# Windowed attention: TensorE's work of a step regrouped, the two heads' products alternate, norms a step later

**Profiler page.** One profiled execution on the slowest core, in us unless ns is written; L12 is line 12 of the kernel. 1 busy time (PEld: TensorE's weight loads), 2 busy tenths in 40 slices (PEclk: granted clock), 3 DMA queues, 4 the chain that ended last, 5 costly groups with the idle time before them and its releaser, 6 DMA issues. The chain is left out here.

```text
span 1121.2 us, 17760 instructions; the slowest of 8 cores (1101.4 to 1121.2 us)
## 1 busy us (share of the span) xinstructions
PE 865.3 (77%) x6075; PEld 474.4 (42%) x6075; DVE 699.1 (62%) x1676; ACT 539.5 (48%) x1505; POOL 257.0 (23%) x294
## 2 busy tenths in 40 slices
PE   2500642885493999999799979989998997998997
PEld 1200520232220232322356655665565575566575
DVE  4499569796394787870374547635754763763763
ACT  2400220565200555558475637744763773773773
POOL 1900019100200000000044304520540540350330
PEclk9855755696755999999798989997998998998998
DMA  4000000400553000000051006202410610510210
GB/s 129 1 0 0 1 1 0 134 1 0 119 58 35 1 1 1 2 1 1 7 166 42 19 1 168 55 1 63 120 30 4 156 44 1 153 39 1 55 34 5
DMA packets 31581, 46.26 MB, mean 41 GB/s; under 512 B 6610, under 2 KB 26995, under 8 KB 30596
## 3 DMA queue, kind: packets, MB, share of 16 engines
q1 hardware_dynamic: 29460, 44.07, 16.4%
q10 hardware_dynamic: 1968, 1.05, 0.4%
q0 software_dynamic: 64, 0.01, 0.0%
HBM read 24.31 MB, written 2.10 MB: 24 GB/s over the span
## 5 line engine op out<-in xcount | busy, mean ns | idle before, releaser
L817 DVE TENSOR_REDUCE part_max<-psum 128x1 f32<-128x512 f32 (+3 forms) x256 | 147.3, 634 | 49.0 <-PE psum L714 41.9
L810 ACT ACTIVATE weights<-psum 128x936 f32<-128x936 f32 (+3 forms) x128 | 110.8, 884 | 130.4 <-PE psum L736 116.5
L1180 ACT ACTIVATE probs<-psum,neg_max,q_scale 128x86 f32<-128x86 f32 (+5 forms) x320 | 130.1, 424 | 42.7 <-DVE neg_max L1259 42.7
L714 PE MATMUL psum<-k_all,q_all 96*128 96x512 bf16 (+3 forms) x256 | 103.4, 427 | 39.4 <-DMA q_all<-query_parts 14.8
L1230 DVE TENSOR_TENSOR products<-psum,tabs 128x464 f32<-128x464 f32 (+5 forms) x192 | 89.5, 526 | 69.0 <-ACT sq_k L1150 34.6
L1094 PE MATMUL psum<-turned_sb,v_win 86*64 86x54 f32 (+5 forms) x1280 | 96.3, 229 | 15.5 <-DVE turned_sb L1276 13.9
L1094 PEld LDWEIGHTS psum<-turned_sb,v_win 86*64 86x64 f32 (+5 forms) x1280 | 83.9, 140 | 50.7 <-DVE turned_sb L1276 48.2
L1315 POOL TENSOR_TENSOR probs<-probs,inv_sums 128x344 f32<-128x344 f32 (+5 forms) x96 | 62.8, 654 | 130.5 <-DVE inv_sums L1268 79.7
L1276 DVE COPY turned_sb<-psum 86x512 f32<-86x512 f32 (+5 forms) x96 | 57.1, 594 | 56.7 <-PE psum L1081 56.5
L1319 POOL MEMSET products<- 128x64 f32 x6 | 0.9, 152 | 382.4 <-POOLq L1800 249.8
L1022 PE MATMUL psum<-ys,w_qk 128*128 128x464 f32 (+5 forms) x192 | 76.8, 525 | 11.5 <-PEq L1343 9.1
(11 more groups left out here) (238 smaller groups left out, 1635.7 us busy)
## 6 DMA issues: line engine op xcount, KB each, us to landing
w_qk<-in_w_qk SPq DMA_DIRECT2D x6, 1024.0 KB
swapped<-products SPq DMA_DIRECT2D x32, 116.0 KB, 2.3
swapped<-products SPq DMA_DIRECT2D x32, 108.0 KB, 2.3
swapped<-products SPq DMA_DIRECT2D x32, 98.0 KB, 2.2
w_v<-in_w_v SPq DMA_DIRECT2D x6, 512.0 KB
wo<-in_w_out SPq DMA_DIRECT2D x6, 512.0 KB
swapped<-products SPq DMA_DIRECT2D x32, 90.5 KB, 2.5
swapped<-products SPq DMA_DIRECT2D x32, 81.5 KB, 2.2
```

The source lines that it names most:

```text
L714: mm = pe.matmul(bank[:, 0:keys], r.q_all[0:MAX_ROW, h, qt * P:(qt + 1) * P], r.k_all[0:MAX_ROW, h, kb * BT:kb * BT + keys], start=True, s ...
L810: act.activation(r.weights[:, i % 4, :, q0:BT], r.pairs[i % 2][:, :, q0:BT], ACT.Exp).then_inc(sem.exp_done, 1)
L817: dve.tensor_reduce(r.part_max[:, a, qt, kb:kb + 1], max_bank(m, i)[1][:, 0:max_keys(qt, kb)], AX.X, ALU.max).then_inc(sem.part_max_done, 1)
L1180: e = act.activation(r.probs[:, n % 3, part, g * kc:(g + 1) * kc], s_ps[part][:, g * kc:(g + 1) * kc], ACT.Exp, bias=r.neg_max[:, n % 2, i ...
```

**Starting point.**

| | before |
|---|---|
| time, median of 3 runs | 1128.97 us (1124.28 to 1139.5) |
| profiled execution, span of the slowest core | 1121.2 us (core 5; the others 1101.4 to 1118.3) |
| mean granted TensorE clock of that core | 0.851 |
| busy: PE, DVE, ACT, POOL | 865.3, 699.1, 539.5, 257.0 us |
| 560 to 740 us, three stretches of 60: PE busy | 58.81, 52.64, 59.17 us |
| the same: granted clock | 0.89, 0.91, 1.00 |
| PE L1094 (sums), whole span | x1280, 96.3 us busy, 15.5 us idle before |
| PE L1068 (scores), whole span | x1280, 66.4 us busy |
| PE L1051 (query norms), whole span | x640, 32.2 us busy |
| one step of the first layer, 606 to 616 us: ACT copy out L1188 | 0.52 us |
| the same: ACT copy of values L1141 | 0.58 us |
| the same: ACT square of the keys L1150 | 0.56 us |
| the same: DVE copy of turned probabilities L1276 | 0.68 us |
| the same: first maximum starts to first exponential starts | 611.05 to 611.78 us |

**Task.**

```python
for i in range(6):
    x = attn_layer(shift_tokens(x), Wqkv[i], q_scale[i], k_scale[i], Wo[i]) + x
    x = ffn_layer(shift_tokens(x), ...) + x

def attn_layer(x, Wqkv, qs, ksc, Wo):           # 16 heads of 64
    q, k, v = split(x @ Wqkv)
    q, k = l2norm(q) * qs, l2norm(k) * ksc
    q = q * cos * scale + rotate_half(q) * sin * scale
    k = k * cos / scale + rotate_half(k) * sin / scale
    # each query sees itself and the 32 keys before it
    attn = softmax(where(mask, -max, q @ k.T * 8))
    return (attn @ v) @ Wo
```

**Change tried.** The head's scores and sums, one head after the other before, are made chunk by chunk for both heads. The mask products of both heads come first, in a function of their own. The query norms take 128 queries' squares at a time instead of 64, for which the squares are stored in chunks of 64 columns. The norms of a unit are made one step later. The order of a step is new on TensorE, ScalarE and VectorE; GpSimd's is the same.

```diff
 norms_q(u):
-                for c in range(lay.chunks):
-                    jj, odd = c // 2, c % 2
-                    mm = pe.matmul(q_banks[n % 2][64 * odd:64 * odd + 64, jj:jj + lay.pairs + 1:lay.pairs], r.sq_q[:, n % 2, s0 + c * qc:s0 + c * qc + 64],
-                                   r.pair_sum[:, :], ...)
+                for jj in range(lay.pairs):
+                    mm = pe.matmul(q_banks[n % 2][:, jj:jj + lay.pairs + 1:lay.pairs], r.sq_q[:, n % 2, jj * P:(jj + 1) * P],
+                                   r.pair_sum[:, :], ...)
-            def score(u, part):
...
+            def hide(u):
+                n = unit(u)
+                pe.wait_ge(sem.k_final, n + 1)
+                pe.wait_ge(sem.summed, 2 * n + 2)
+                for part in range(2):
+                    if u > 0:
+                        pe.wait_ge(sem.exponentiated, 2 * n - 1 + part)
+                    pe.matmul(s_ps[part][:, 0:lay.cols], r.ident_bf[:, :], r.mask_bf[:, mask], start=True, stop=False, ...)
+
+            def score(u):
+                n = unit(u)
                 for c in range(lay.chunks):
                     jj, odd = c // 2, c % 2
+                    for part in range(2):
+                        rows = slice(64 * part, 64 * part + 64)
+                        mm = pe.matmul(s_ps[part][64 * odd:64 * odd + qc, jj * kc:(jj + 1) * kc],
+                                       r.q_rot[rows, ...], r.k_rot[rows, ...], start=False, stop=True, ...)
+                        if c == lay.chunks - 1:
+                            mm.then_inc(sem.scored, 1)
-            def attend(u, part):
...
+            def attend(u):
+                n = unit(u)
+                pe.wait_ge(sem.turned_copied, 2 * n + 2)
+                wait(pe, sem.out_copied, n)
+                pe.wait_ge(sem.v_copied[1], values_by(u))
                 for c in range(lay.chunks):
                     first = c // 2 * P + c % 2 * 64
+                    for part in range(2):
+                        head = 2 * u + part
+                        mm = pe.matmul(o_ps[64 * part:64 * part + 64, c * qc:(c + 1) * qc], r.v_win[...], r.turned_sb[0:kc, part, first:first + qc], ...)
+                        if c == lay.chunks - 1:
+                            mm.then_inc(sem.attended, 1)
 TensorE, each step t (every line only where its unit is there):
-                project(t + 4, range(2))
                 project_values(values_in(t))
                 turn(t, 0)
-                score(t + 2, 0)
-                score(t + 2, 1)
-                attend(t, 0)
-                turn(t, 1)
-                norms_k(t + 4)
-                project_out(outputs_in(t))
-                attend(t, 1)
-                norms_q(t + 4)
+                norms_k(t + 3)
+                norms_q(t + 3)
+                project(t + 4, range(2))
+                turn(t, 1)
+                project_out(outputs_in(t))
+                hide(t + 2)
+                score(t + 2)
+                attend(t)
 ScalarE, each step:
                 copy_out(t - 1)
-                square(t + 4)
-                copy_values(values_in(t))         # for t < 0 behind the inversions
+                copy_values(values_in(t))
                 invert_k(t + 3)
                 invert_q(t + 3)
+                square(t + 4)
                 exponentials(t + 2, 0)
                 exponentials(t + 2, 1)
 VectorE, each step:
+                copy_values(values_in(t))
+                copy_turned(t, 0)
                 invert_sums(t + 1, 0)
                 invert_sums(t + 1, 1)
                 multiply(t + 4, 0)
+                copy_turned(t, 1)
                 multiply(t + 4, 1)
-                copy_values(values_in(t))
-                copy_turned(t, 0)
+                finish_keys(t + 3)
+                scale_queries(t + 3)
                 maximum(t + 2, 0)
                 maximum(t + 2, 1)
-                finish_keys(t + 3)
-                scale_queries(t + 3)
-                copy_turned(t, 1)
```

More of the change, by code:

```diff
@@ L38 @@
 MID = ((0, P), (P, P), (2 * P, INNER2 - 2 * P))
-SQ_PAD = 24
 KC_MAX = 64 + WINDOW
@@ L1048, in norms_q @@
                 pe.wait_ge(sem.multiplied, 4 * n + 4)
+                for jj in range(lay.pairs):
+                    mm = pe.matmul(q_banks[n % 2][:, jj:jj + lay.pairs + 1:lay.pairs], r.sq_q[:, n % 2, jj * P:(jj + 1) * P],
+                                   r.pair_sum[:, :], start=True, stop=True, skip_group_check=True)
+                mm.then_inc(sem.q_norm_made, 1)
+            def hide(u):
[5 more added lines that the diff above has]
+                        pe.wait_ge(sem.exponentiated, 2 * n - 1 + part)
+                    pe.matmul(s_ps[part][:, 0:lay.cols], r.ident_bf[:, :], r.mask_bf[:, mask], start=True, stop=False, skip_group_check=True)
@@ L1049, in norms_q @@
+            def score(u):
+                n = unit(u)
                 for c in range(lay.chunks):
                     jj, odd = c // 2, c % 2
-                    mm = pe.matmul(q_banks[n % 2][64 * odd:64 * odd + 64, jj:jj + lay.pairs + 1:lay.pairs], r.sq_q[:, n % 2, s0 + c * qc:s0 + c * qc + 64],
-                                   r.pair_sum[:, :], start=True, stop=True, skip_group_check=True)
-                mm.then_inc(sem.q_norm_made, 1)
-            def score(u, part):
[L1056 to L1065, removed]
-                for c in range(lay.chunks):
-                    jj, odd = c // 2, c % 2
[L1068 to L1072, removed]
@@ new lines, in score @@
+                    for part in range(2):
+                        rows = slice(64 * part, 64 * part + 64)
+                        mm = pe.matmul(s_ps[part][64 * odd:64 * odd + qc, jj * kc:(jj + 1) * kc],
+                                       r.q_rot[rows, n % 2, s0 + c * qc:s0 + (c + 1) * qc],
+                                       r.k_rot[rows, n % 2, k0 + c * qc:k0 + c * qc + kc],
+                                       start=False, stop=True, skip_group_check=True)
+                        if c == lay.chunks - 1:
+                            mm.then_inc(sem.scored, 1)
@@ L1082, in turn @@
                 mm.then_inc(sem.turned, 1)
-            def attend(u, part):
+            def attend(u):
                 n = unit(u)
[L1086 to L1091, removed]
+                pe.wait_ge(sem.turned_copied, 2 * n + 2)
+                wait(pe, sem.out_copied, n)
+                pe.wait_ge(sem.v_copied[1], values_by(u))
                 for c in range(lay.chunks):
                     first = c // 2 * P + c % 2 * 64
-                    mm = pe.matmul(o_ps[64 * part:64 * part + 64, c * qc:(c + 1) * qc], r.v_win[0:kc, c, head * DH:(head + 1) * DH],
-                                   r.turned_sb[0:kc, part, first:first + qc], start=True, stop=True, skip_group_check=True)
-                mm.then_inc(sem.attended, 1)
+                    for part in range(2):
+                        head = 2 * u + part
+                        mm = pe.matmul(o_ps[64 * part:64 * part + 64, c * qc:(c + 1) * qc], r.v_win[0:kc, c, head * DH:(head + 1) * DH],
+                                       r.turned_sb[0:kc, part, first:first + qc], start=True, stop=True, skip_group_check=True)
+                        if c == lay.chunks - 1:
+                            mm.then_inc(sem.attended, 1)
             def project_out(units):
@@ L1110, in _ @@
             for t in STEPS:
-                if there(t + 4):
-                    project(t + 4, range(2))
                 for j in values_in(t):
@@ L1116, in _ @@
                     turn(t, 0)
+                if there(t + 3):
+                    norms_k(t + 3)
+                    norms_q(t + 3)
+                if there(t + 4):
+                    project(t + 4, range(2))
+                if there(t):
+                    turn(t, 1)
+                    project_out(outputs_in(t))
                 if there(t + 2):
-                    score(t + 2, 0)
-                    score(t + 2, 1)
+                    hide(t + 2)
+                    score(t + 2)
                 if there(t):
-                    attend(t, 0)
-                    turn(t, 1)
-                if there(t + 4):
-                    norms_k(t + 4)
-                if there(t):
-                    project_out(outputs_in(t))
-                if there(t):
-                    attend(t, 1)
-                if there(t + 4):
-                    norms_q(t + 4)
+                    attend(t)
             project_out((UNITS - 1,))
@@ L1149, in square @@
                     act.wait_ge(sem.projected, 2 * n + i + 1)
-                    act.activation(to[:, n % 2, x0:WIN], bank[:, 0:WIN - x0], ACT.Square).then_inc(sem.squared, 1)
+                    if i == 0:
+                        act.activation(to[:, n % 2, x0:WIN], bank[:, 0:nk], ACT.Square).then_inc(sem.squared, 1)
+                    else:
+                        act.activation(to[:, n % 2, 0:64 * lay.chunks].rearrange("p (c q) -> p c q", q=64)[:, :, 0:qc],
```

(21 more changed lines are left out.)

**Forecast.** The prediction took a longer loop between ScalarE and VectorE to replace TensorE as the bound of the windowed layers: +56 us in the steps, -21 at the layers' ends, net +35, so 1164 us, range 1128 to 1200.

**Outcome.** Run time went up by 8.7%.

The changed kernel takes 1229.36 us (median of 4 runs, 1226.12 to 1232.77) against 1131.74 us of the kernel before in the same comparison: a ratio of 1.087, 95% interval 1.079 to 1.095. The profiled execution's span is 1227.8 us on its slowest core. In some executions, of any kernel here, the cores of one half of the chip run some per cent slower at a lower clock; ratios are taken without these, so a ratio can differ from the quotient of two medians.

The account below looks back on a forecast made before the run.

Parts of the forecast that it names:

- TensorE sets the pace before, and that its work shrinks: Windowed layers: TensorE goes without a gap, 9.77 us a first-layer step; the change takes about 1.1 us off.
- The query norms: TensorE's norms of the queries: forecast to save 0.1 us of a step.
- a loop over ScalarE and VectorE takes over: Exponentials, copies, inversions, squares, products, keys, maximum: 11.1 us over 9.77 in the first layer, 8.8 against 7.1 in the fourth.
- once the values' product waits for the copy out: TensorE from t = 1: turn and key norms stand behind the odd values product, so the inversion comes about 2 us later.
- +56 us for the steps: Loss over all six layers' steps: +12 us in each of the first two, +8 in each of the other four.
- -21 for the ends of the layers: Gain outside the steps: 2.5 us of epilogue a layer, where TensorE still sets the pace, and about 1 of prologue.
- two intervals of +1.3, three of +3.3: Step intervals in each of the first two layers, together +12 us a layer.
- +8 in each of the other four: Loss in us of each of the four layers after the first two, part of the +56.
- VectorE's finished keys into the loop with their own 0.8 us: VectorE, ahead of the maxima: finished keys and query scale counted as 0.8 us of the first layer's 11.1 us loop.
- TensorE's part of a step with values as 2 us: First layer from t = 1: turn and key norms behind the waiting values product delay the inversion by about 2 us.
- The rival that the loop is hidden: Products or maxima do not close the loop; TensorE's 1.1 us come through in 48 steps: about 1090 us; faster given 0.12.

**Why the prediction was right in kind and too small in size.**

**The cause.** The change put a unit's exponentials behind work of other units that itself waits for the last exponentials, or for a transfer by DMA. Three moves take the loss away while TensorE's new work stays: ScalarE's squares ahead of its inversions, as before; VectorE's maxima ahead of the finished keys, as before; and ScalarE's copies of the sums and of the values between the two heads' exponentials instead of behind them, a place that neither kernel had. With all three the changed kernel took 1128.5 us, beside 1137.2 of the kernel before in the same comparison and 1229.4 without the moves. The first alone gave 1210.6 us, the first two 1164.8, the third alone 1201.9. So putting back ScalarE's squares and VectorE's maxima leaves 1.035 of the 1.087. What the copies remove is a wait that the kernel before did not have: TensorE's step now begins with the values' products, and these wait for ScalarE's copy out (27.5 us in all), where before the projection stood first and they did not wait (0.0 us).

**That TensorE sets the pace before, and that its work shrinks: right in part.** The scores of both heads take 0.82 us instead of twice 0.80, the sums 1.14 instead of twice 1.14. That is 1.9 us a step, more than the 1.1 that the prediction gave for both and the norms. The query norms it had wrong, a saving of 0.1 us: 8 instructions that load 128 columns take 0.95 us, 16 that load 64 took 0.63. But the tiling put alone into the kernel before took 61 us off TensorE's busy time (865.3 to 804.5) and only 1.1% off the kernel (0.989 of before, 1113.2 us), and the fourth layer's steps without values stayed at 7.1 us. TensorE's sums then waited for VectorE's turned copies, 26.5 us in all against 13.9.

**That a loop over ScalarE and VectorE takes over: right for the late steps.** From the durations of its links the prediction summed the loop to 8.8 us in a step of the fourth layer; the trace has 8.25 where no values are made, with every link starting as the one before ends. For the first layer it gave 11.1 us a step, and 13.1 once the values' product waits for the copy out; the later steps took 15.9, 16.4 and 16.1.

**The size: wrong.** It gave +56 us for the steps and -21 for the ends of the layers. Taken between the starts of ScalarE's first and eighth inversion of each layer, the steps took 299.3 us before (62.9, 54.8, 46.4, 46.3, 47.5, 41.5) and 423.5 after (89.0, 83.6, 65.7, 64.9, 62.0, 58.3): +124. The rest of the span from the first of them on took 259.2 and 241.1: -18, close to the forecast, in part by luck: the stretches between two layers' steps changed by -8, -8, -3, -3 and +3 us. So the step that failed is the price of the steps, "two intervals of +1.3, three of +3.3" in each of the first two layers (+12; measured +26 and +29) and "+8 in each of the other four" (measured +19, +19, +15, +17). It priced the links of the loop by their durations and left out what they wait for. In the fourth layer the seven intervals were 4.6, 7.0, 6.5, 8.5, 7.3, 7.1, 5.3 us before and 6.1, 10.5, 10.3, 13.3, 8.2, 8.2, 8.2 after: 13.6 of the 18.6 us come from the first four. Three things were not in the sum:

- It took a full step as the price of before for the early steps too, which in truth were shorter.
- It put VectorE's finished keys into the loop with their own 0.8 us. In the early steps they wait for the swapped halves of the products (the rotation's other half), which come by DMA; the maxima now stand behind that wait, and the exponentials of the fourth layer began 5.3 us after ScalarE was free. The maxima ahead of the keys were worth some 44 us (1.074 to 1.035).
- It took TensorE's part of a step with values as 2 us. The copy of the values, too, stood behind the exponentials and held the turn, once a layer, at its first turn: 26.8 us of waits beside the 27.5 for the copy out. And the part behind the wait ran partly at 1.2 GHz instead of 2.4. In one step of the first layer, 16.7 us from copy out to copy out, behind a wait of 3.82 us, the projection took 3.33 us at a granted clock of 0.50; at the full clock the same four instructions took 1.75. Over that layer's attention PE's granted clock was 0.78 against 0.88 before. How much of the loss the clock makes by itself, no run separates.

The Trainium skill (TensorEngine Tiling (Array Packing), PSUM Bottleneck) warns that tiling speeds up TensorE but not the evacuation of PSUM, which may then limit. The kernel with the tiling alone agrees: the turned copies for which its sums waited are VectorE's copies out of PSUM. In the changed kernel the busy time of ScalarE and VectorE stayed at 536 and 701 us of 1228, and moving their work about, without any less of it, took the loss away.

**The rival that the loop is hidden**, with some 1090 us, is refuted: the late steps' rows show it closed. And even without the loop, with the tiling alone, the time was 1113.2 us.

**One more expectation that fell.** That TensorE's old order would keep its norms out of the loop, so that ScalarE's and VectorE's orders alone would cost 3 to 5%. They cost 16.2% (1306.3 us). The norms of the unit projected in the same step waited for its products, 52 us in all, and their weight loads for its squares, 51; and VectorE's turned copies, now ahead of its maxima, waited 147 us for TensorE's turns (47 in the changed kernel). TensorE's part of the change so gives back about half of what the other orders cost; whether by the later norms or the earlier second turn stays open. Open is also how far each single move would go alone in the other orders, as they overlap: the copies were worth 18 us with the loop there and some 36 without. The maxima alone, without the squares, were not tried.

**What to carry to other kernels.**

Where each engine does its work in program order, a faster engine is worth only what the orders of the others leave: before an order is changed, follow the last operation of a step through everything written ahead of the next step's first, and price each item by its waits, not by its duration. Put what feeds the next unit's chain (maxima, squares) ahead of what may wait for a DMA or for another unit, and put a copy that frees a bank where its input is already there, between two halves of a long run if need be. Price a pipeline's first steps by themselves; of what the fourth layer's steps lost, 13.6 of 18.6 us lay in the first four of seven.

**What the runs showed of the hardware.**

Sums with a contraction over 86 rows and 64 weight columns ran at 71 ns an instruction while they stayed on one half of the columns (16 in 1.14 us) and at 36 when they alternated between the halves (32 in 1.14); scores over 64 rows went from 50 ns to 26 when the rows alternated as well as the columns. The Trainium skill (TensorEngine Tiling (Array Packing), Instruction Overhead) gives an overhead of about 60 cycles a matmul, by estimate 25 ns at 2.4 GHz. The 26 ns of a score instruction do not contradict it, but each of them moved 86 columns, and no run here separates the overhead from them. Fewer but wider weight loads were no gain for products of two columns: 8 of 128 columns took 0.95 us, 16 of 64 columns 0.63, both at a granted clock of 1.0.
